# Projection stage of a transformer block: order of loads, weight splits, normalisation and value tiles, and four store slots

### What does this kernel compute?

```python
residual = x
h = _ada_norm(x, cond, ln1_g, ln1_b, ada1_w, ada1_b)
q = _split_heads(h @ wq + bq)
k = _split_heads(h @ wk + bk)
v = _split_heads(h @ wv + bv)
sin, cos = _rotary_sin_cos(x.shape[1])
q = _apply_rotary(q, sin, cos)
k = _apply_rotary(k, sin, cos)
scores = jnp.einsum('bhqd,bhkd->bhqk', q, k) / np.sqrt(HD).astype(np.float32)
scores = jnp.where(attn_mask[:, None, None, :], scores, -jnp.inf)
attn = jax.nn.softmax(scores, axis=-1)
out = jnp.einsum('bhqk,bhkd->bhqd', attn, v)
out = out.transpose(0, 2, 1, 3).reshape(x.shape[0], x.shape[1], H)
x = residual + out @ wo + bo
residual = x
h = _ada_norm(x, cond, ln2_g, ln2_b, ada2_w, ada2_b)
ff = jax.nn.gelu(h @ ff_w1 + ff_b1, approximate=False) @ ff_w2 + ff_b2
return residual + ff
```

### What does the change do?

The change touches the projection stage alone. SyncE issues the load of the input for the chunk after next ahead of the tables. The two weight pieces of a chunk are split by ScalarE and VectorE at the end of their lists for the chunk, and not among the first pairs. VectorE normalises after the second pair of products and not after the first, and scales value tiles 0 and 1 between the third and the fourth pair, and 2 and 3 behind the fourth. The high and low parts of q and k have four store slots and not two. VectorE's wait at pairs 0 and 1 is for the pair two before it, and not for all of the chunk before. The brackets around `NT // 2` leave every value as it was.

```diff
--- before.py
+++ after.py
@@ -436,11 +436,12 @@
         sb, ps, sem = allocators(nc, ctx)
 
         xs = tiles["xs"]
+        NSTORE = 4
         hf = sb("hf", [P, FT, CH])
         h = sb("h", [P, 2, 2, FT, CH], F16)
         turned = sb("turned", [P, 2, 4, CH])
         scaled_table = sb("scaled_table", [P, 2, 2, CH])
-        qhl = sb("qhl", [P, 2, 2, CH], F16)
+        qhl = sb("qhl", [P, NSTORE, 2, CH], F16)
         vt = sb("vt", [P, TT, D])
         pieces_max = sb("pieces_max", [P, 2 * FT])
         raw = sb("raw", [P, 2, FF])
@@ -466,7 +467,7 @@
         table_scaled = sem("table_scaled", "scalar")
         qhi_ready = sem("qhi_ready", "scalar")
         qlo_ready = sem("qlo_ready", "gpsimd")
-        q_stored = [sem(f"q_stored{n}", "sync") for n in range(2)]
+        q_stored = [sem(f"q_stored{n}", "sync") for n in range(NSTORE)]
         v_done = sem("v_done", "tensor")
         vt_ready = sem("vt_ready", "vector")
         v_stored = sem("v_stored", "sync")
@@ -537,15 +538,15 @@
                     load_piece(sp, 0, n, n)
 
                 def chunk(c, par):
+                    if exists(c + 2):
+
+                        sp.wait_ge(t_done, START + (c + 1) * FT)
+                        load_x(c + 2, par)
                     if exists(c + 1):
 
                         at = (c + 1) * CH % S
                         sp.wait_ge(table_scaled, START + 2 * (c + 1))
                         load_tables(sp, d, tiles["table"], slice(at, at + CH), table_loaded)
-                    if exists(c + 2):
-
-                        sp.wait_ge(t_done, START + (c + 1) * FT)
-                        load_x(c + 2, par)
                     for t in range(NT):
                         out = [rows_of(part, t) for part in d["qk"][t // FT]]
                         if splits(c) and t < 2:
@@ -553,14 +554,14 @@
                             sp.wait_ge(raw_lo_ready[t], START + c - FIRST)
                             load_piece(sp, par, c - FIRST - par + t, t)
                         sp.wait_ge(qhi_ready, START + c * NT + t + 1)
-                        sp.dma_start(out[0][:, :, bass.ds(c * CH, CH)], qhl[:, t % 2, 0, :])\
-                          .then_inc(q_stored[t % 2], 16)
+                        sp.dma_start(out[0][:, :, bass.ds(c * CH, CH)], qhl[:, t % NSTORE, 0, :])\
+                          .then_inc(q_stored[t % NSTORE], 16)
                         sp.wait_ge(qlo_ready, START + c * NT + t + 1)
-                        sp.dma_start(out[1][:, :, bass.ds(c * CH, CH)], qhl[:, t % 2, 1, :])\
-                          .then_inc(q_stored[t % 2], 16)
-                        if isinstance(c, int) and t % 2 and c * NT // 2 + t // 2 + 2 < 2 * PIECES:
-
-                            n = c * NT // 2 + t // 2 + 2
+                        sp.dma_start(out[1][:, :, bass.ds(c * CH, CH)], qhl[:, t % NSTORE, 1, :])\
+                          .then_inc(q_stored[t % NSTORE], 16)
+                        if isinstance(c, int) and t % 2 and c * (NT // 2) + t // 2 + 2 < 2 * PIECES:
+
+                            n = c * (NT // 2) + t // 2 + 2
                             sp.wait_ge(piece_max_ready, n - 1)
                             load_piece(sp, n // PIECES, n % PIECES, n % 2)
                     sp.wait_ge(vt_ready, START + (c + 1) * TT)
@@ -569,8 +570,8 @@
 
                 for c in range(NCH):
                     chunk(c, c % 2)
-                for n in range(2):
-                    sp.wait_ge(q_stored[n], START + NCH * NT * 16)
+                for n in range(NSTORE):
+                    sp.wait_ge(q_stored[n], START + NCH * NT // NSTORE * 32)
                 sp.wait_ge(v_stored, START + NCH * 16)
 
             @block.tensor
@@ -594,10 +595,10 @@
                         w = wa[t // FT]
                         m, odd = t % FT // 2, t % 2
                         if t >= 4:
-                            pe.wait_ge(products_ready, START + PROD * (c * NT // 2 + t // 2 - 2) + 2 * (odd + 1))
+                            pe.wait_ge(products_ready, START + PROD * (c * (NT // 2) + t // 2 - 2) + 2 * (odd + 1))
                         else:
 
-                            pe.wait_ge(products_ready, START + PROD * (c * NT // 2))
+                            pe.wait_ge(products_ready, START + PROD * (c * (NT // 2)))
                         for n, (wp, hp) in enumerate(SPLIT):
                             for f in range(FT):
                                 if t == 0 and n < 2:
@@ -637,7 +638,8 @@
 
                     slot, banks = pair % 2, pair % 2 * 2
 
-                    dve.wait_ge(qlo_ready, START + c * NT + (2 * (pair - 1) if pair >= 2 else 0))
+                    if pair or not (isinstance(c, int) and c == 0):
+                        dve.wait_ge(qlo_ready, START + c * NT + 2 * (pair - 1))
                     w, m = divmod(pair, 2)
                     dve.wait_ge(table_scaled, START + 2 * c + w + 1)
                     for odd in range(2):
@@ -660,15 +662,17 @@
                     for pair in range(NT // 2):
                         table_products(c, pair)
                         if isinstance(c, int) and c < FIRST:
-                            piece_max(c * NT // 2 + pair)
-                        if pair == 0 and exists(c + 2):
+                            piece_max(c * (NT // 2) + pair)
+                        if pair == 1 and exists(c + 2):
                             normalise(c + 2, par, Steps(dve, dve_step, START + (c + 2) * LN_STEPS))
-                        if splits(c) and pair in (1, 2):
-                            split_low(c, par, pair - 1)
-                    for t in range(TT):
-                        values(c, t)
+                        if pair >= 2:
+                            for t in (2 * pair - 4, 2 * pair - 3):
+                                values(c, t)
                     if isinstance(c, int) and c == FIRST - 1:
                         scale_weights()
+                    if splits(c):
+                        for n in range(2):
+                            split_low(c, par, n)
 
                 def split_low(c, par, n):
 
@@ -730,8 +734,8 @@
                 def high(c, t):
                     act.wait_ge(rotated, START + c * NT + t + 1)
 
-                    act.wait_ge(q_stored[t % 2], START + (c * (NT // 2) + t // 2) * 32)
-                    act.activation(qhl[:, t % 2, 0, :], turned[:, t // 2 % 2, t % 2 * 3, :], ACT.Copy)\
+                    act.wait_ge(q_stored[t % NSTORE], START + (c * (NT // NSTORE) + t // NSTORE) * 32)
+                    act.activation(qhl[:, t % NSTORE, 0, :], turned[:, t // 2 % 2, t % 2 * 3, :], ACT.Copy)\
                        .then_inc(qhi_ready, 1)
 
                 def scale_table(c, w):
@@ -739,7 +743,7 @@
                     if w == 0:
                         act.wait_ge(table_loaded, START + (c + 1) * 64)
                     if not (isinstance(c, int) and c == 0):
-                        act.wait_ge(products_ready, START + PROD * ((c - 1) * NT // 2 + 2 * w + 2))
+                        act.wait_ge(products_ready, START + PROD * ((c - 1) * (NT // 2) + 2 * w + 2))
                     act.activation(scaled_table[:, w], tiles["table"][:, :, :], ACT.Copy,
                                    scale=keep["sc"][:, C_Q + w:C_Q + w + 1]).then_inc(table_scaled, 1)
 
@@ -748,11 +752,12 @@
                         for half in HALVES:
                             affine(c + 1, 1 - par, half)
                     for t in range(NT):
-                        if splits(c) and t in (0, 2):
-                            split_high(c, par, t // 2)
                         high(c, t)
                         if t % FT == FT - 1 and exists(c + 1):
                             scale_table(c + 1, t // FT)
+                    if splits(c):
+                        for n in range(2):
+                            split_high(c, par, n)
                     if isinstance(c, int) and c == FIRST - 1:
 
                         act.wait_ge(ff_scale_ready, 1)
@@ -784,12 +789,13 @@
                     pair, odd = divmod(t, 2)
                     mine, other, op = ((0, 2, ALU.subtract), (3, 1, ALU.add))[odd]
                     both = turned[:, pair % 2]
-                    pool.wait_ge(products_ready, START + PROD * (c * NT // 2 + pair) + 3 + odd)
+                    pool.wait_ge(products_ready, START + PROD * (c * (NT // 2) + pair) + 3 + odd)
                     pool.tensor_tensor(both[:, mine, :], both[:, mine, :], both[:, other, :], op).then_inc(rotated, 1)
 
                 def low_of(c, t):
                     pool.wait_ge(qhi_ready, START + c * NT + t + 1)
-                    pool.tensor_tensor(qhl[:, t % 2, 1, :], turned[:, t // 2 % 2, t % 2 * 3, :], qhl[:, t % 2, 0, :], ALU.subtract)\
+                    pool.tensor_tensor(qhl[:, t % NSTORE, 1, :], turned[:, t // 2 % 2, t % 2 * 3, :],
+                                       qhl[:, t % NSTORE, 0, :], ALU.subtract)\
                         .then_inc(qlo_ready, 1)
 
                 def chunk(c, par):
```

### What does the profiler show before the change?

How to read it: one execution, slowest core, us unless ns; L and a number is a source line. 1 busy time by engine, 2 the same in 40 slices (tenths; PEclk the granted TensorE clock), 3 DMA queues, 4 the chain that set the end, 5 groups by cost and what they waited for, 6 DMA issues and landing times. The chain is left out here.

```text
span 2864.6 us, 76638 instructions
## 1 busy us (share of the span) xinstructions
PE 2707.6 (95%) x27921; PEld 1223.7 (43%) x27921; DVE 1846.6 (64%) x3152; ACT 1640.1 (57%) x2595; POOL 1619.7 (57%) x843
## 2 busy tenths in 40 slices
PE   5888879999999999999999999999689999999999
PEld 4333423443454443444444454444334444444444
DVE  6767548888887888878888878888532332233221
ACT  2233304888888888878888888888531233123312
POOL 1556733888887887877888878878621012101210
PEclk9998977999999999999999999999889999999999
DMA  5554441002002002011020020020111011101100
GB/s 218 163 167 135 147 113 45 26 23 54 27 18 61 20 25 56 25 32 42 26 54 25 20 63 20 22 60 17 44 40 45 1 45 45 45 0 45 45 15 15
DMA packets 120226, 149.50 MB, mean 52 GB/s; under 512 B 20369, under 2 KB 85009, under 8 KB 118845
## 3 DMA queue, kind: packets, MB, share of 16 engines
q1 hardware_dynamic: 119006, 143.74, 16.7%
q10 hardware_dynamic: 868, 0.86, 0.1%
HBM read 101.54 MB, written 42.75 MB: 50 GB/s over the span
## 5 line engine op out<-in xcount | busy, mean ns | idle before, releaser
L1093 DVE TENSOR_REDUCE block_max<-max_ps 128x1 f32<-128x512 f32 x2128 | 1345.7, 684 | 271.3 <-PE max_ps L1150 260.7
L1068 ACT ACTIVATE probs<-st_ps,sc 128x512 f32<-128x512 f32 x2048 | 1269.2, 685 | 337.6 <-PE st_ps L1190 332.1
L1005 POOL TENSOR_TENSOR psum<-probs 128x1024 f32<-128x1024 f32 x512 | 1206.8, 2378 | 368.6 <-PE l_ps L1216 368.6
L1150 PE MATMUL max_ps<-kst,qst 97*32 97x512 f16 x8512 | 872.0, 389 | 20.2 <-DMA kst<-mask_add 19.8
L1190 PE MATMUL st_ps<-qst,kst 99*32 99x512 f16 x8192 | 826.2, 380 | 14.9 <-issue 10.6
L1205 PE MATMUL o_ps<-probs,vst 128*32 128x512 f32 x4112 | 538.4, 592 | 0.0
L1150 PEld LDWEIGHTS max_ps<-kst,qst 97*32 97x32 f16 x8512 | 256.4, 97 | 433.3 <-DVE block_max L1093 259.0
L1190 PEld LDWEIGHTS st_ps<-qst,kst 99*32 99x32 f16 x8192 | 246.0, 96 | 365.3 <-ACT probs L1068 142.7
L1385 PE MATMUL u_ps<-hC,w 128*128 128x512 f16 x1536 | 333.5, 379 | 1.8 <-ACT hC L1471 0.7
L1395 PE MATMUL y_ps<-w,gh 128*128 128x512 f16 x1536 | 334.0, 379 | 0.0
L1517 POOL TENSOR_TENSOR hC<-hfC,hC 128x512 f16<-128x512 f32 x32 | 36.0, 1157 | 476.8 <-ACT hC L1471 476.8
(11 more groups left out here) (114 smaller groups left out, 1504.2 us busy)
## 6 DMA issues: line engine op xcount, KB each, us to landing
raw<-in_L_cond_ff_w SPq DMA_DIRECT2D x16, 1024.0 KB, 7.2
kst<-k_hi SPq DMA_DIRECT2D x18, 512.0 KB
vst<-v SPq DMA_DIRECT2D x9, 1024.0 KB, 11.4
qst<-q_hi SPq DMA_DIRECT2D x68, 128.0 KB, 2.8
inv_sum<-inverses SPq DMA_DIRECT2D x132, 64.0 KB, 2.0
xs<-in_x SPq DMA_DIRECT2D x8, 1024.0 KB, 7.7
v<-vt SPq DMA_DIRECT2D x8, 1024.0 KB, 5.0
xsC<-in_x SPq DMA_DIRECT2D x8, 1024.0 KB, 8.3
```

Of the source, the lines that this page charges most:

```text
L1005: pool.tensor_tensor(psum2[:, j % 2, heads, :], probs[:, k % NSLOT, heads, :], probs[:, (k + 1) % NSLOT, heads, :], ALU.add).then_inc(sums ...
L1068: act.activation(probs[:, kt % NSLOT, hd, :], st_ps[:, n % RING, :], ACT.Exp, scale=keep["sc"][:, C_ALPHA:C_ALPHA + 1]).then_inc(probs_rea ...
L1093: dve.reduce_max(block_max[:, par, j // NQ, j % NQ:j % NQ + 1], max_ps[:, slot, :], AX.X).then_inc(max_used, 1)
L1150: mm = pe.matmul(max_ps[c:c + HD, use % RING, :], qst[0:rows, u % NSLOT, hd, qt * P + c:qt * P + c + HD], kst[0:rows, u // NQ % 2, hd, kc ...
```

### How fast was the old version?

| what | value |
|---|---|
| median of 3 runs | 2863.96 us (2862.93 to 2868.14) |
| the profiled execution: its own time, its span | 2866.45 us, 2864.6 us |
| busy over the span: PE, DVE, ACT, POOL | 95%, 64%, 57%, 57% |
| window 200 to 250 us: PE, DVE, ACT, POOL busy | 42.63, 30.60, 19.16, 30.58 us |
| window 200 to 250 us: granted PE clock, DMA share, GB/s | 0.93, 0.54, 173 |
| window 350 to 400 us: PE busy, granted clock, DMA share | 42.44 us, 0.96, 0.33 |

### Faster or slower?

The edit saved 1.1% of the run time.

| | before | after |
|---|---|---|
| median of 4 runs each | 2863.85 us (2862.93 to 2868.14) | 2832.49 us (2828.88 to 2834.87) |
| ratio, 95% interval | | 0.9885 (0.9871 to 0.9900) |
| profiled execution: its own time, its span | 2866.45 us, 2864.6 us | 2828.88 us, 2827.1 us |
| attention's first matmul | 412.21 us | 377.83 us |

The change makes the kernel 31.4 us faster by the medians. The profiled execution of after is the quickest of its four, so the two spans differ by more, 37.5 us. Of these, 412.21 - 377.83 = 34.4 us lie ahead of attention's first matmul; the other 3 us lie in stages that the change does not touch, and are of the size by which executions of one kernel differ.

The account below looks back on a forecast made before the run. TensorE was taken to bound the projection stage, its list held up by VectorE. Gains of 37 us in chunks 2 to 5, - 3 + 12 - 4, sum to 42 us, giving 2822 us, range 2810 to 2843 us.

Parts of the forecast that it names:

- The bound: Projection stage: TensorE's list bounds it, held up by VectorE; at most 52 us can be won in chunks 1 to 5.
- Chunks 0 and 1: Projection stage: these chunks keep the maxima in front of the first value tile and win 6 us each.
- Chunk 2: Projection stage: 34.5 us expected, with about 3 us lost again to chunk 1's later last products, GpSimd's maximum, scales and first affine.
- The end of the stage: Projection stage's end: the last pair comes behind two value tiles, so last stores and attention come some 4 us later.
- the earlier load of the input: SyncE's list: with its load going first, the input has long landed before the normalisation; no separate size given.
- The way in which it could have ended slower: Chunk borders: late splits delay the next chunk's affine and first products by over 10.9 us; 2868 us for instance; slower 0.02.

### Why was the prediction nearly right, and where its sum was too large?

The prediction was 2822 us, with a range of 2810 to 2843 us; the kernel took 2832.49 us, against 2863.85 us before. It named the direction and most of the mechanism, and promised 42 us where 31.4 us came.

**The main cause.** TensorE stood still where VectorE's list had a long piece of work ahead of what TensorE needed. Two parts together remove this: the normalisation goes behind the second pair, and the weight splits go to the chunk's end. With only these two put into the kernel before, it took 2830.88 us, a ratio of 0.9886 where the whole change has 0.9885. With the normalisation moved alone it took 2865.51 us, a ratio of 1.0001: TensorE's 33.7 us of waiting for products vanished, and the wait at the value tiles rose from 12.5 to 46.3 us. With the whole change but the normalisation back, it took 2865.99 us; with the whole change but the splits back, 2857.32 us. Neither part is worth anything near its share without the other.

**The bound.** The prediction had TensorE as the engine whose list bounds the stage and 52 us as the most that chunks 1 to 5 could win. This held: in the trace after, the wait for products is gone and chunks 3 to 5 take 33.6, 35.0 and 35.0 us, a mean of 34.5 us, the figure that was predicted for them.

**Chunks 0 and 1.** Predicted were 6 us for each, 12 us for both; measured were 9.7 + 3.3 = 13.0 us. The sum is right by luck, since two misses cancel. In chunk 1 TensorE still waited 3.6 us for value tile 0, and its next 24 matmuls took 7.04 us, where 24 take 5.34 us at the full clock. The prediction had the input landed long before the normalisation; in chunk 1 it took 14.3 us to land, and VectorE waited 2.5 us for it.

**Chunk 2: the term that was mis-sized.** Predicted were 34.5 us and 3 us more for the late last products of chunk 1 and the feed-forward scales behind them, 37.5 us; it took 44.1 us, and these 6.6 us are most of what is missing. The trace shows 4.20 us at the transposes, where ScalarE waits for the scales, and 3.36 us at value tile 0. With ScalarE's wait moved behind this place, to the first split that uses the scales, the chunk still took 44.4 us, with 8.94 us at the value tile: VectorE's list was a limit as well. In it the normalisation had been priced at 9.0 us, from a chunk in which GpSimd was idle during its small steps. In its new place it runs beside GpSimd's rotations and took 14.1 us in chunk 2 and 11.3 to 11.6 us in chunks 3 to 5. With GpSimd held during it, it took 11.0 us and 7.4 to 7.8 us, and chunk 2 took 39.4 us, so 4.7 of the 6.6 us came back. The other 1.9 us were not taken apart. A duration was carried to a place with another neighbour, and the kernel before had shown what that costs: in its own chunk 2, beside GpSimd's work, the normalisation took 12.8 us.

**The end of the stage.** Predicted was a loss of 4 us, since the last pair comes behind two value tiles; the wait ahead of attention's first matmul went from 19.77 to 24.22 us, a loss of 4.4 us. With the value tiles back behind the fourth pair it was 20.4 us, so their place costs it.

**What the sum had left out.** Chunk 6 has the splits of chunk 5 at its start and lost 1.1 us. The four parts of the stage, 13.0 us in chunks 0 and 1, 26.9 us in chunks 2 to 5, -1.1 us in chunk 6 and -4.4 us at the end, give 34.4 us up to attention's first matmul in the two profiled executions, where 42 us were promised. The medians of the whole kernel differ by 31.4 us; the 3 us between these two numbers are not settled, and are of the size by which executions of one kernel differ.

**The parts that were thought useful and are not.** The prediction counted the earlier load of the input as a help. With the load put back behind the tables the kernel took 2835.02 us, ratio 0.9902 (0.9885 to 0.9920), which overlaps with the change's interval (0.9871 to 0.9900): in chunk 4 the input then took 6.8 us to land and not 8.9 us, and VectorE waited 0.31 us for it. Value tiles between the pairs took about 13 us off TensorE's wait at the value tiles, and gave most of it back at the transposes and at the stage's end; with them put back behind the fourth pair the kernel took 2838.58 us, 6 us more by the medians with intervals that overlap. Since two parts alone give the whole gain, the remaining ones (load, value tiles, four store slots, shorter wait at pairs 0 and 1) come to nothing together that these runs can tell. The store slots and the shorter wait were not tried by themselves.

**The way in which it could have ended slower**, the late splits holding up the next chunk, fits only the waits of 0.7 to 0.8 us at the transposes of chunks 4 to 6.

### What carries over to other kernels?

When a piece of work is moved in an engine's list, write down what then stands ahead of each of the other engine's demands: the wait goes to the next demand unless that one has slack too, and here one move alone won 0 us and two together 33 us. Price the moved piece by its new neighbours, not by its old duration, and look at the whole of the next stretch before a wait is called the cause: removing the longest visible wait of a chunk changed its length by 0.3 us.

### What did the runs show of the hardware that was not expected?

VectorE's small steps (128x4) took 1.07 to 1.20 us beside GpSimd's work and 0.16 us without, each slow one ending with a GpSimd instruction. The four statistics ahead of them (128x512) took 2.46 to 2.48 us in every kernel, beside GpSimd's work as without it. The four instructions behind them, which scale the input (128x512), took 1.9 us together without it and 3.4 to 3.6 us beside GpSimd's work in chunks 3 to 5 of the kernel before.

The granted clock fell during a wait and came back late. In the kernel with the normalisation moved alone, the busy time and granted clock (the column after POOL) around a wait of 8.40 us were:

```profile
217.00:222.30 5.30, 5.30 (x25) 2.25 (x23) 5.07 (x9) 1.92 (x2) 0.02 (x1) 1.00 0.60 195
222.30:230.70 8.40, 0.06 (x1) 0.00 (x0) 8.40 (x11) 3.42 (x6) 7.72 (x5) 0.73 0.22 66
230.70:234.50 3.80, 3.75 (x9) 1.34 (x10) 0.65 (x1) 0.63 (x1) 3.80 (x5) 0.50 0.42 129
234.50:238.70 4.20, 4.20 (x16) 1.74 (x15) 0.75 (x1) 1.67 (x2) 2.20 (x2) 0.77 0.34 100
```

The 24 matmuls behind that wait took 8.13 us, against 5.34 us at the full clock of 2.4 GHz; in the first 3.8 us the granted clock was 0.50, which is the level of 1.2 GHz. Behind a wait of 3.36 us, 24 matmuls took 7.04 us; behind one of 0.89 us, 5.35 us. The length of a wait does not settle it alone: behind one of 3.24 us in the kernel before, 24 matmuls also took 5.35 us, at a granted clock of 1.00, and behind one of 2.09 us they took 7.04 us. In the ten traces, waits of 2.09 to 9.94 us for products or value tiles were followed by 24 matmuls that took 6.77 to 8.30 us, 1.4 to 3.0 us more than at the full clock, with that one exception. The Trainium skill, page "TensorE: Matmul & The Clock Gate", section "What's actually happening", states that the array is throttled to 1.2 GHz by default and that activity releases it to 2.4 GHz; the levels of 0.50 and 1.00 in the rows agree.

A load's time from issue to landing is not a constant of its size: in chunks 1 to 5 the 1 MB of input took 8.9 to 14.3 us when issued ahead of the tables, and 6.8 to 10.2 us when issued behind them. In chunk 4 it was issued 4.4 us earlier ahead of them and landed some 2 us earlier.
